# Second mixture fed by scattered rows in place of gathers, with the last attention's normalisation on ScalarE

## The diff under test

- The last attention scatters the whole normalised row, with its choices, weights and targets behind it (262 fp32 numbers), to its place in the expert's block of `rows1`. The store of `z1`, the table and the gathers go. The second mixture loads an expert's block plainly and finds weight and target of each row by four operations of VectorE; rows without a token are left out of the scatter by its bounds check.
- In the last attention ScalarE writes the normalised rows of both norms, and `base`; VectorE makes only the bias and scale. The maximum of the scores is negated where it is taken, with its scale put into the queries and keys. All 16 steps are unrolled (12 before).
- Setup no longer fills the table, `z1`'s and the output's padding, and fills `rows1` with zeros later.
- In the first mixture VectorE casts the weights of the next pair ahead of the present pair's work, and the wait for stored rows stands in an operation of its own (`places`).

```diff
-STRIDE1 = 768
+STRIDE1 = 656
+ROW1 = D + 3 * K1
 # setup, SyncE
-            sp.wait_ge(S("init_made"), 1 + QV)
-            sp.dma_start(k.table1.rearrange("(p c) w -> p (c w)", p=P), k.init1[:]...)
 # first mixture, VectorE
             def mine_of(m, v, lap):
                 dve.wait_ge(S(f"m0_x{v}"), lap * 16 + 16)
-                dve.wait_ge(S(f"m0_stored{v}"), (lap + 1) * 16 * SC)
...
+            def places(m, v, lap):
                 dve.wait_ge(S("m0_found"), m + 1)
+                dve.wait_ge(S(f"m0_stored{v}"), (lap + 1) * 16 * SC)
                 dve.tensor_tensor(target[:, v], found[:, v, :, 1], k.spare[:], ALU.add).then_inc(S("m0_target"), 1)
...
+                    for m, u, v in both:
+                        dve.wait_ge(S("m0_h"), m + 1)
+                        cast(u, (v + 2) % TURN, i * 2 + v // 2 + 1)
...
+                    for m, u, v in both:
+                        places(m, v, i)
                     for m, u, v in both:
                         lower(m + 2, u)
-                    for m, u, v in both:
-                        cast(u, (v + 2) % TURN, i * 2 + v // 2 + 1)
 # last attention, SyncE
-                    sp.dma_start(k.z1[bass.ts(r.t, P), :], z3[:, r.par]).then_inc(S(f"la_stored{r.par}"), 16)
 # last attention, ScalarE
+                if r:
+                    r.made(act, S("la_less3"))
...
+                    act.activation(row[:, r.const % ROWS, 0:D], k.h[:, r.t, :], ACT.Identity, bias=less3[:, r.par:r.par + 1],
+                                   scale=k.rstd[:, bass.ds(r.t, 1)]).then_inc(S("la_z3"), 1)
...
+                    act.activation(base[:, r.par], k.h[:, r.t, :], ACT.Identity, bias=less3[:, r.par:r.par + 1],
+                                   scale=more3[:, r.par:r.par + 1]).then_inc(S("la_base"), 1)
...
+                    act.activation(z[:, a.par], k.h[:, a.t, :], ACT.Identity, bias=less[:, a.par:a.par + 1],
+                                   scale=k.rstd[:, bass.ds(a.t, 1)]).then_inc(S("la_z"), 1)
 # last attention, VectorE
-                    dve.tensor_scalar(z3[:, r.par], k.h[:, r.t, :], k.mv[:, r.t, 0:1], k.rstd[:, bass.ds(r.t, 1)],
-                                      ALU.subtract, ALU.mult).then_inc(S("la_z3"), 1)
+                    dve.tensor_scalar(more3[:, r.par:r.par + 1], k.rstd[:, bass.ds(r.t, 1)], 1.0, None, ALU.add
+                                      )
+                    dve.tensor_scalar(less3[:, r.par:r.par + 1], k.mv[:, r.t, 0:1], k.rstd[:, bass.ds(r.t, 1)], -1.0,
+                                      ALU.mult, ALU.mult).then_inc(S("la_less3"), 1)
 # last attention, GpSimd
-                    pool.tensor_tensor(base[:, r.par], k.h[:, r.t, :], z3[:, r.par], ALU.add).then_inc(S("la_base"), 1)
...
-                            pool.indirect_dma_start(out=k.table1, ..., in_=pay[:, pr.par, t, n, :], ...)
+                            pool.indirect_dma_start(out=k.rows1, ..., in_=row[:, (2 * pr.const + t) % ROWS], ...)
 # second mixture, SyncE
+                    for r in range(ROUNDS):
+                        of = rows_of[x_.t, 2 * r * P:min(2 * r + 2, SC - 1) * P]
+                        sp.dma_start(x[:, x_.par, 2 * r:min(2 * r + 2, SC - 1)], of.rearrange("(c p) w -> p c w", p=P)
+                                     ).then_inc(S(f"m1_x{x_.par}_{r}"), 16)
...
-                    sp.dma_start(slots[:, x_.par], table_rows[x_.t]).then_inc(S(f"m1_slots{x_.par}"), 16)
 # second mixture, GpSimd
-                    for c in range(SC):
-                        n = rows(c)
-                        pool.indirect_dma_start(out=x[0:n, x_.par, c, :], out_offset=None, in_=k.z1, ...)
```

More of the change, by code:

```diff
@@ L28 @@
 E1, K1, CAP1, I1 = 8, 2, 641, 1024
-STRIDE1 = 768
+STRIDE1 = 656
 SLOTS1 = 644
+ROW1 = D + 3 * K1
+CHOICES1, WEIGHTS1, TARGETS1 = (slice(D + n * K1, D + (n + 1) * K1) for n in range(3))
 FC1 = I1 // P
@@ L168, in allocate @@
     k.trash1 = sb("trash1", [P, 1], F32)
-    k.ids = sb("ids", [P, TILES], U32)
+    k.target1 = sb("target1", [P, TILES], F32)
+    k.spare1 = sb("spare1", [P, -(-SLOTS1 // P)], F32)
     k.stats = sb("stats", [P, 2, 6], F32)
@@ L225, in _ @@
                                pattern=[[1, P]], channel_multiplier=-1)
-            pool.iota(k.ids[:], pattern=[[P, TILES]], base=0, channel_multiplier=1)
+            pool.iota(k.target1[:], pattern=[[P, TILES]], base=-TOKENS, channel_multiplier=1,
+                      allow_small_or_imprecise_dtypes=True)
+            pool.iota(k.spare1[:], pattern=[[P, -(-SLOTS1 // P)]], base=TOKENS, channel_multiplier=1,
+                      allow_small_or_imprecise_dtypes=True)
             pool.iota(rowi[:], pattern=[[0, 1]], base=0, channel_multiplier=1).then_inc(S("iotas"), 1)
@@ L242, in _ @@
         def _(dve):
-            dve.wait_ge(S("iotas"), 3)
+            dve.wait_ge(S("iotas"), 2)
             dve.tensor_scalar(in_group[:], rowi[:], QROWS - 1, None, ALU.bitwise_and).then_inc(S("group_made"), 1)
@@ L297, in _ @@
             sp.dma_start(k.shared_bf[:], k.io["shared"]).then_inc(S("weights_loaded"), 16)
+            sp.wait_ge(S("init_made"), QV)
             view = k.rows0.rearrange("(p c) w -> p c w", p=P)
@@ L850, in _ @@
             sp.wait_ge(S("setup_done"), 2)
-            for rows in (k.z1[TOKENS:, :], k.out[TOKENS:, :]):
-                view = rows.rearrange("(c p) d -> p c d", p=P)
-                sp.dma_start(view, bc(k.zeros[:, 0:D].unsqueeze(1), view.shape)).then_inc(S("zero_rows_set"), 16)
             view = k.shares[0:TOKENS * K0, :].rearrange("(p c w) d -> p c (w d)", p=P, w=2)
@@ L859, in _ @@
             sp.wait_ge(S("rows0_set"), 64)
-            sp.wait_ge(S("zero_rows_set"), 96)
+            sp.wait_ge(S("zero_rows_set"), 64)
+            view = k.rows1.rearrange("(p c) w -> p c w", p=P)
+            sp.dma_start(view, bc(k.zeros[:, 0:ROW1].unsqueeze(1), view.shape)).then_inc(S("rows1_set"), 16)
+            sp.wait_ge(S("rows1_set"), 16)
 def first_mixture(k):
@@ L1183, in last_attention @@
         sb = lambda n, s, d: k.sb("la_" + n, s, d, ctx)
+        ROWS = 8
         bank = k.bank
@@ L1188, in last_attention @@
         qk, v = sb("qk", [P, 2, 2, KD, P], F32), sb("v", [P, 2, D], F32)
-        mx, shift = sb("mx", [P, 2], F32), sb("shift", [P, 2], F32)
+        shift = sb("shift", [P, 2], F32)
+        less, less3, more3 = (sb(n, [P, 2], F32) for n in ("less", "less3", "more3"))
         probs, total, recip = sb("probs", [P, 2, P], F32), sb("total", [P, 2], F32), sb("recip", [P, 2], F32)
         pT = sb("pT", [P, 2, P], F32)
-        z3, z3T = sb("z3", [P, 2, D], F32), sb("z3T", [P, 2, KD, P], F32)
+        row, z3T = sb("row", [P, ROWS, ROW1], F32), sb("z3T", [P, 2, KD, P], F32)
         base = sb("base", [P, 2, D], F32)
@@ L1203, in last_attention @@
         wsum, wr = sb("wsum", [P, 2, 1], F32), sb("wr", [P, 2, 1], F32)
-        to, pay = sb("to", [P, 2, 2, K1], U32), sb("pay", [P, 2, 2, K1, 2], U32)
+        to = sb("to", [P, ROWS // 2, 2, K1], U32)
         B_ZT, B_QK, B_V, B_S, B_PT, B_O, B_Z3T, B_R = range(8)
         LOGITS, RANKS = slice(0, 2 * E1), slice(2 * E1, 4 * E1)
-        DEPTH, FIRST, TURN = 6, 12, 4
-        scale = D ** -0.5
+        DEPTH, FIRST, TURN = 6, TILES, 8
+        side_scale = D ** -0.25
         block = k.block
@@ L1308, in body @@
             def body(at):
-                f, s, p, r, cc = at(1), at(2), at(3), at(4), pair(at(5))
+                a, f, s, p, r, cc = at(0), at(1), at(2), at(3), at(4), pair(at(5))
+                if r:
+                    r.made(act, S("la_less3"))
+                    r.before(act, S("la_z3T_turned"), 2)
+                    if r.const >= ROWS:
+                        act.wait_ge(S(f"r1_scattered{r.const % ROWS // 2}"), r.const // ROWS * 32 * K1)
+                    act.activation(row[:, r.const % ROWS, 0:D], k.h[:, r.t, :], ACT.Identity, bias=less3[:, r.par:r.par + 1],
+                                   scale=k.rstd[:, bass.ds(r.t, 1)]).then_inc(S("la_z3"), 1)
                 if p:
@@ L1320, in body @@
                     s.before(act, S("la_pT_turned"), 2)
-                    act.activation(probs[:, s.par], bank[B_S][:, 0:P], ACT.Exp, bias=shift[:, s.par:s.par + 1], scale=scale,
+                    act.activation(probs[:, s.par], bank[B_S][:, 0:P], ACT.Exp, bias=shift[:, s.par:s.par + 1],
                                    accum_out=total[:, s.par:s.par + 1]).then_inc(S("la_probs"), 1)
@@ L1329, in body @@
                     f.before(act, S("la_scores"), 2)
-                    act.copy(qk[:, f.par].rearrange("p n c q -> p (n c q)"), bank[B_QK][:]).then_inc(S("la_qk"), 1)
+                    act.activation(qk[:, f.par].rearrange("p n c q -> p (n c q)"), bank[B_QK][:], ACT.Copy, scale=side_scale
+                                   ).then_inc(S("la_qk"), 1)
                 if r:
+                    if r.const >= 2:
+                        act.wait_ge(S(f"la_out{r.par}"), r.lap() * 16)
```

(105 more changed lines are left out.)

31 lines of the change are left out of this document (5 added, 26 removed).

## What the kernel has to compute

```python
h = tok(x)                                     # attention in segments of every second token
h = h + attn16(layernorm(h))                   # 16 heads, causal
h = h + moe0(layernorm(h))                     # 32 experts, 4 per token, capacity 256, and a shared one
h = h + causal_attention(layernorm(h))         # one head, D = 256: the "last attention"
x = layernorm(h).reshape(2048, 256)            # the second mixture, 8 experts, 2 per token
probs = softmax(x @ router_w.T); k_probs, k_idx = top_k(probs, 2); k_probs /= k_probs.sum(-1)
rank = position of each (token, choice) among those of its expert;  keep = rank < 641
buf[expert, rank] = x[token]                   # kept rows only
out_buf = silu(buf @ w1[e]) @ w2[e]            # 256 -> 1024 -> 256
h = h + x + sum over the 2 choices of keep * k_probs * out_buf[expert, rank]
```

## The kernel as it stood

| of the profiled execution | value |
|---|---|
| its own time | 712.84 us |
| its span | 710.0 us |
| TensorE busy | 586.0 us (83%) |
| VectorE busy | 482.2 us (68%) |
| ScalarE busy | 370.3 us (52%) |
| GpSimd busy | 327.3 us (46%) |
| TensorE's mean granted clock | 0.919 of full speed |
| chain that ended last, by engine | PE 56%, DVE 16%, issue 11%, DMA 6%, POOL 5%, ACT 4% |

### Its profile

The page is one execution under the profiler, slowest core; times in us unless marked ns, Lnnn a source line. Parts: engine busy times, 40 slices in busy tenths (PEclk is TensorE's granted clock), DMA queues, the critical chain, the costliest instruction groups (busy, mean ns, idle before and its releaser), DMA issues.

```text
span 710.0 us, 15776 instructions
## 1 busy us (share of the span) xinstructions
PE 586.0 (83%) x4993; PEld 511.3 (72%) x4993; DVE 482.2 (68%) x1556; ACT 370.3 (52%) x918; POOL 327.3 (46%) x340
## 2 busy tenths in 40 slices
PE   6789999999984577609988840899999999999993
PEld 5567777777753476508877720799999999999993
DVE  4854999999978768726889971466574846657461
ACT  4558888888861256603444320556282745628250
POOL 2210355554556336621376775425565456455504
PEclk9999999999975979958999955699999999999998
DMA  8997111000000356745457212143636345362502
GB/s 290 349 384 306 33 45 38 23 8 11 13 13 10 103 150 196 209 154 210 158 128 128 83 46 82 53 134 46 160 57 150 119 74 170 43 159 51 97 8 30
DMA packets 55879, 80.24 MB, mean 113 GB/s; under 512 B 14502, under 2 KB 44418, under 8 KB 53776
## 3 DMA queue, kind: packets, MB, share of 16 engines
q1 hardware_dynamic: 41744, 62.41, 28.4%
q0 software_dynamic: 14080, 17.15, 11.8%
HBM read 44.03 MB, written 42.32 MB: 122 GB/s over the span
## 4 chain that ended last, share of the span: by engine, by line
PE 56%; DVE 16%; issue 11%; DMA 6%; POOL 5%; ACT 4%; POOLq 1%; DVEq 1%; ACTq 0%; SPq 0%
PE psum L1657 17%; PE psum L1681 16%; DMA la_ac<-shares 3%; PE psum L449 2%; PE psum L542 2%; PE psum L468 2%; PE psum L1278 2%; PE psum L1696 2%; PE psum L1002 2%; POOL table L1539 1%; DMA shares<-m_yw,m_target 1%; PE psum L477 1%; PE psum L495 1%; DVE ha_q L785 1%; ACT ha_probs L571 1%
## 5 line engine op out<-in xcount | busy, mean ns | idle before, releaser
L1635 POOL DMA_INDIRECT out<-m_yw,m_slots x48 | 73.6, 1533 | 95.1 <-DVE m_yw L1791 83.1
L1681 PE MATMUL psum<-m_w2h,m_hh 128*128 128x256 f32 x320 | 92.4, 289 | 0.0
L820 POOL DMA_INDIRECT rows<-ha_row,ha_to x64 | 65.9, 1030 | 55.6 <-DVE ha_row L723 37.5
L1681 PE MATMUL psum<-m_w2h,m_hl 128*128 128x256 f32 x320 | 90.1, 281 | 0.0
L1681 PE MATMUL psum<-m_w2l,m_hh 128*128 128x256 f32 x320 | 89.8, 281 | 0.0
L1799 DVE TENSOR_TENSOR m_hl<-m_hf,m_hh 128x644 fp32r<-128x644 f32 x64 | 53.0, 828 | 40.7 <-ACT m_hh L1745 38.8
L1739 ACT ACTIVATE m_hf<-psum 128x644 f32<-128x644 f32 x64 | 45.1, 704 | 65.3 <-PE psum L1657 65.2
L571 ACT ACTIVATE ha_probs<-psum,ha_shift 128x128 f32<-128x128 f32 x256 | 73.6, 383 | 9.2 <-DVE ha_shift L648 9.0
L1624 POOL DMA_INDIRECT m_x<-z,m_slots x48 | 56.8, 1183 | 45.7 <-DMA m_slots<-table 33.2
L1681 PEld LDWEIGHTS psum<-m_w2h,m_hh 128*128 128x128 f32 x320 | 60.4, 189 | 1.5 <-DVE m_hl L1799 1.4
L1681 PEld LDWEIGHTS psum<-m_w2l,m_hh 128*128 128x128 f32 x320 | 60.3, 189 | 0.0
(11 more groups left out here) (271 smaller groups left out, 1558.7 us busy)
## 6 DMA issues: line engine op xcount, KB each, us to landing
raw<-in_w SPq DMA_DIRECT2D x16, 1024.0 KB, 5.0
rows<-zeros SPq DMA_DIRECT2D x4, 2176.0 KB, 19.0
shares<-zeros SPq DMA_DIRECT2D x4, 2048.0 KB, 17.1
la_ac<-shares SPq DMA_DIRECT2D x16, 512.0 KB, 4.8
m_x<-rows SPq DMA_DIRECT2D x20, 272.0 KB, 3.5
m_raw<-in_moe SPq DMA_DIRECT2D x20, 192.0 KB
z<-la_z SPq DMA_DIRECT2D x16, 128.0 KB, 3.5
out<-la_base SPq DMA_DIRECT2D x16, 128.0 KB
```

What stands on the lines that cost most here:

```text
L820: pool.indirect_dma_start(out=k.rows0, out_offset=bass.IndirectOffsetOnAxis(ap=to[:, t.quad, n:n + 1], axis=0), in_=row[:, t.quad], in_off ...
L1635: pool.indirect_dma_start(out=k.out, out_offset=bass.IndirectOffsetOnAxis(ap=slots[0:n, c_.par, c, 0:1], axis=0), in_=yw[0:n, c, :], in_of ...
L1681: mm = pe.matmul(bank[B_Y + c % 2][0:n, 0:D], part[:, f, c * P:c * P + n], w[:, f], start=f == 0 and j == 0, stop=f == FC1 - 1 and j == 2)
```

## A guess before measuring

The prediction took TensorE to bound the second mixture, and VectorE and TensorE to be near their bound in the last attention. Gains of 8 + 4 + 1 + 4 = 17 us gave 692 us, range 684 to 702 us.

## Timing with the edit

New time over old: 1.0325, so slower.

The changed kernel takes 732.92 us (median; 732.15 to 735.23) against 709.67 us for the kernel before: 23 us slower, ratio 1.0325 with a 95% interval of 1.0287 to 1.0364.

What follows compares the result with a forecast made beforehand.

Steps and rivals of the forecast that it cites:

- Last attention: Last attention: 4 us gained by relieving VectorE of two normalisations, 1 us by taking the output store off GpSimd's queue.
- the 4 us forecast for taking work off VectorE: Last attention: VectorE saves net 0.3 to 0.5 us for each of 16 tiles; TensorE lets about half through, 4 us.
- The 1 us forecast for taking the output's start off GpSimd: Last attention: GpSimd no longer holds the output store and the loads behind it on the queue, 1 us gained.
- Handover: Start of the second mixture: one plain load, 4 us with the wait, replaces 12 us of slots and gathers; 8 us gained.
- First mixture: First mixture: the wait for stored rows (3.68 and 3.51 us on the chain) moves behind other VectorE work, 4 us gained.
- setup and the larger zero fill: Setup and the larger filling with zeros: counted as nothing in the sum.
- The rival that was named: Scatters of 1 KB rows: 32 landings not overlapping take 112 us against 95, giving about 714 us; chance of slower 0.04.

## Review

### Why the prediction was wrong

**The main cause.** Forecast were 692 us, a gain of 17; measured were 732.92, a loss of 23. The loss comes from the order of operations on ScalarE in the last attention. The normalised row stands there at the head of each step and waits for a bias that VectorE makes late in the same step; the copy of the turned probabilities, ready long before, waits behind it, TensorE waits for the copy, and VectorE's next step waits for TensorE. With the row alone moved behind the exponentials, the kernel took 704.04 us, 28.9 less; with the bias alone made earlier on VectorE and the row left at the head, 706.05 us. Either end of the same wait brings back more than the whole loss. The Trainium skill says on the page "PSUM — Partial Sum Buffer", section "Engine vs sequencer instructions", that ScalarE's queue is strictly first in, first out. The trace agrees: in a step from the middle of the changed kernel's last attention, the copy began 1.7 us after its input was there, and only once the row was under way.

**Last attention, the step that failed (forecast -5 us, measured +26.9).** The prediction said that two normalisations leave a VectorE that is busy for 50.87 of 55 us, which was to give 4 us, and that ScalarE "has room", 22.56 of 55. It compared shares of busy time and did not follow where in ScalarE's step the new operations stand, nor what they wait for. At full clock a step takes 7.27 to 7.44 us in the middle of the changed kernel's last attention and 5.60 us with the row moved. From the first tile's projections to the last's, 15 steps, it is 110.2 against 83.7 us: 26.5 of the 29.2 us by which the last attention is longer (150.6 against 121.4 us). Of these, 4.0 us are three projections at a lower clock, told below.

**What the relief of VectorE is worth.** With the norms on ScalarE in a better place, and the output's start on GpSimd, the kernel took 701.40 us; with the norms back on VectorE as well, 700.43, and the last attention 119.0 and 118.2 us. The intervals of the ratios overlap (0.9855 to 0.9895, 0.9836 to 0.9869): the 4 us forecast for taking work off VectorE are not there, even with the order mended. (By its own terms, half of 0.3 to 0.5 us for each of 16 tiles, the forecast was 2.4 to 4 us.) On VectorE the two norms, 0.44 and 0.41 us a tile, gave way to two biases of 0.21 each, and the operation that adds the small constant to the mean and variance of the first norm (`mv` from `la_agga`) took 0.41 us instead of 0.23; why it did is not shown. The 1 us forecast for taking the output's start off GpSimd was not there either: with the output's start alone put back on GpSimd, the changed kernel was 7.4 us faster (725.52 us).

**Handover (forecast -8 us, measured -6.7).** The mechanism was right: one plain load of 2.62 us replaces slots and gathers, and the second mixture behind it keeps its time, 260.8 against 260.5 us. The load was even shorter than the 4 us put for it, but the term was a little too large: before, the first round of transposes had been hidden behind the later gathers, and now both rounds follow the load, 4.9 us instead of 2.3 until the first layer starts.

**First mixture (forecast -4 us, measured -0.7 from its list of experts to the next load, and between -1.4 and +0.7 in the five other kernels with the same code).** VectorE's wait for stored rows, 6.1 us in all before, did go. It was replaced by waits of the cast that now stands ahead, as VectorE's lines show, from 228 to 312 us (busy us, mean ns | idle us before, what ended it); first two of the kernel before, then the cast of the changed kernel:

```profile
L1105 DVE CAST m_wts<-m_raw 128x768 fp32r<-128x768 bf16 x18 | 9.4, 564 | 0.2 <-issue 0.2
...
L1119 DVE SCALAR_TENSOR_TENSOR m_mine<-m_x,m_order_f 128x16 f32<-128x16 f32 x18 | 4.1, 229 | 6.3 <-DMA shares<-m_yw,m_target 6.1
```

```profile
L1099 DVE CAST m_wts<-m_raw 128x768 fp32r<-128x768 bf16 x18 | 10.1, 568 | 9.3 <-PE psum L996 5.0 <-DMA m_raw<-in_moe 4.0 <-issue 0.3
```

5.0 us for the products it is put behind and 4.0 us for weights that have not landed; the line had waited 0.2 us before. On the chain, 2.57 and 3.28 us of loading weights stand where 3.68 and 3.51 us of storing rows stood. The wait changed its name and its place and little of its length. Ahead of it, setup and the larger zero fill were counted as nothing, and the list of experts begins at 232.62 us against 230.87 before, and between 230.67 and 233.16 in the other five.

**The rival that was named.** Scatters of 1 KB rows were to be the way to a slower kernel, at 714 us. They weren't: the kernel with those scatters and the norms on VectorE took 700.43 us. The sum of that rival was wrong too: it took the 32 scatters to be issued over 95 us, and the trace of the kernel before has them from 356.0 to 431.8, 76 us. With 76 it would have come to about 733 us, the measured time, by coincidence. The forecast range (684 to 702 us) holds the 701.40 us of the kernel with the row moved and the output's start back on GpSimd, but not the 704.04 us with the row alone moved: of the 17 us forecast, some 9.5 were reached with the norms on ScalarE (against 710.86 us of the kernel before, measured beside it).

**What stays open.** With the norms back on VectorE and the output's start on GpSimd, the last attention takes 118.2 us against 123.7 before, 5.5 us less, though this work is on its old engines. Two loads of the shares stood on the chain of the kernel before (start us, us, what):

```profile
359.49 8.92 DMA la_ac<-shares
...
378.37 8.01 DMA la_ac<-shares
```

They are no longer on it; only the first load is. The store of the normalised rows, which is gone, went through the same queue; that it is the cause was not tested alone. Two other parts of the change are in every kernel measured here and may have a share: VectorE's scaling of the scores' maximum is gone (0.145 us a tile before), and all 16 steps are unrolled.

### What to carry to other kernels

Work moved to an engine "with room" is paid by its place in that engine's queue: ask of each moved operation what it waits for at that point, and what already stands ready behind it. The loop through three engines showed in this profile as VectorE and TensorE losing busy time together (50.87 to 34.61 and 49.53 to 39.27 of 55 us) while each waited for the next; the mending was an order, not a shorter operation. And when a wait leaves an operation, look at what the operation that takes its place will wait for.

### What was not expected of the hardware

- In the profiled execution the granted clock added to the loss. In the changed kernel's last attention three of the projections on the chain after 345 us took 3.0 to 3.2 us where the others took 1.80, together 4.0 us more. Two windows over projections, one of each kind (stretch, its us, engines' busy us, granted clock, DMA share, GB/s):

```profile
386.90:388.80 1.90, 1.90 (x20) 1.90 (x19) 1.75 (x12) 0.07 (x2) 0.57 (x1) 1.00 0.03 9
401.60:405.00 3.40, 3.40 (x19) 3.40 (x18) 3.13 (x21) 0.14 (x2) 1.23 (x3) 0.52 0.01 5
```

  Full speed is 2.4 GHz; the slow one ran at 0.52 of it, near the lower level of 1.2 GHz. TensorE had stood idle ahead of both, 1.96 and 1.97 us for the copied probabilities, and only the second time was it followed by the lower clock. With the row moved, and TensorE's waits gone with it, the stretch from 345 to 400 us shows a mean of 1.00, against 0.94. But with the output's start alone moved to GpSimd, TensorE's waits stay (14.4 us, the longest 1.9), and the mean is 1.00 too; one projection ahead of that stretch is slow (3.34 us from 340.81). So it stays open what brought the clock down, and most of the loss is there without the lower clock: that kernel's last attention took 140.6 us against 119.0 with the row moved as well.
- An operation of ScalarE on 128 x 256 numbers with a bias and a scale for each partition took 0.59 to 0.61 us, where its copies of the same size out of PSUM took 0.36 to 0.38 and VectorE's normalisation 0.41 to 0.43. The Trainium skill, page "ScalarE: Activation LUTs", section "What ACT_TABLE_LOAD costs", gives 186 ns, 0.833 ns for each number of a partition, and some 93 ns for each operand of that kind. By it 256 numbers with two such operands are estimated at 585 ns, and the trace agrees.
- Scattering whole rows was not dearer than scattering 8 bytes of each: GpSimd took 1.09 us for an issue against 1.12 before (means), and the landing took 2.9 us against 4.1 (medians). The Trainium skill, page "DMA: Bandwidth & Descriptors", section "Specifications", says that transfers below 512 bytes are done as a read, a change and a write. The shorter landing goes the same way, and no run here separates that from the load on the queues.
